# The bank of the attention denominators is drawn from three PSUM banks instead of seven

**Trace summary.** How to read it: one execution, slowest core, us unless ns; L and a number is a source line. 1 busy time by engine, 2 the same in 40 slices (tenths; PEclk the granted TensorE clock), 3 DMA queues, 4 the chain that set the end, 5 groups by cost and what they waited for, 6 DMA issues and landing times.

```text
span 2358.3 us, 74773 instructions
## 1 busy us (share of the span) xinstructions
PE 2272.6 (96%) x32578; PEld 1767.1 (75%) x32578; DVE 1932.4 (82%) x3346; ACT 1425.8 (60%) x2267; POOL 810.8 (34%) x864
## 2 busy tenths in 40 slices
PE   3999999999999999999999999999999999999995
PEld 2777777777777777777777777777777777777774
DVE  6679888888888889888889888879888889887766
ACT  5556657556556556657566657556657566657554
POOL 5233233333233333233333233333233333233222
PEclk7999999999999999999999999999999999999997
DMA  5001101111111111112111101111111111101111
GB/s 175 20 20 38 53 24 57 56 56 37 40 37 56 56 56 38 51 25 56 56 56 38 56 21 56 55 56 37 53 23 56 56 56 38 56 21 39 38 38 37
DMA packets 49656, 111.52 MB, mean 47 GB/s; under 512 B 8241, under 2 KB 10289, under 8 KB 45234
## 3 DMA queue, kind: packets, MB, share of 16 engines
q1 hardware_dynamic: 49330, 106.74, 15.3%
HBM read 72.12 MB, written 34.60 MB: 45 GB/s over the span
## 4 chain that ended last, share of the span: by engine, by line
PE 94%; DVE 2%; issue 1%; SPq 1%; ACT 0%; DMA 0%; POOL 0%; DVEq 0%; ACTq 0%; POOLq 0%
PE bank L1011 39%; PE att L1011 24%; PE att L1127 6%; PE att L1152 6%; PE att L1040 6%; PE att L1069 3%; PE bank L1078 2%; PE att L1143 2%; PE bank L1115 2%; PE bank L1163 1%; PE bank L1069 1%; DVE acc_psum L717 1%; PE att L1095 1%; PE bank L1095 1%; DMA qT<-in_L_attn_w_attn_dram 0%
## 5 line engine op out<-in xcount | busy, mean ns | idle before, releaser
L458 ACT ACTIVATE xhat<-res,nmr,rstd 128x512 f32<-128x512 f32 x384 | 302.6, 809 | 361.8 <-DVE nmr L687 290.6
L475 ACT ACTIVATE ffr<-ffs,b1c,w1c 128x512 f32<-128x512 f32 (+2 forms) x544 | 424.4, 805 | 19.6 <-DVE acc_psum L717 13.3
L717 DVE SCALAR_TENSOR_TENSOR acc_psum<-ffr,w2c,acc_psum 128x512 f32<-128x512 f32 (+2 forms) x510 | 378.8, 743 | 48.6 <-ACT ffr L475 27.3
L371 POOL TENSOR_SCALAR_AFFINE_SELECT A<-A 128x512 f32<-128x512 f32 x256 | 156.6, 635 | 711.2 <-ACT A L435 711.2
L360 POOL TENSOR_TENSOR res<-res,hbout 128x512 f32<-128x512 f32 x256 | 351.8, 1391 | 4.0 <-ACT xhat L458 3.4
L679 DVE BATCH_NORM_STATS2 st<-res 128x6 f32<-128x512 f32 x384 | 260.6, 679 | 16.4 <-DMA res<-in_L_attn_x_dram 10.8
L367 POOL TENSOR_TENSOR A<-qT,A 128x512 f32<-128x512 f32 x128 | 165.2, 1294 | 240.2 <-DVE zc L762 116.4
L1011 PE MATMUL att<-xh,wa_h 128*128 128x512 f32 x584 | 233.4, 400 | 1.9 <-DVE xl L696 1.9
L1011 PE MATMUL att<-xl,wa_h 128*128 128x512 f32 x584 | 231.3, 396 | 0.0
L1011 PE MATMUL att<-xh,wa_l 128*128 128x512 f32 x584 | 231.2, 396 | 0.0
L338 POOL TENSOR_SCALAR nmr<-mv 128x4 f32<-128x4 f32 x96 | 21.9, 228 | 555.4 <-DVE mv L681 555.4
(11 more groups left out here) (142 smaller groups left out, 5149.1 us busy)
## 6 DMA issues: line engine op xcount, KB each, us to landing
xf<-scratch SPq DMA_DIRECT2D x128, 256.0 KB, 4.5
res<-in_L_attn_x_dram SPq DMA_DIRECT2D x31, 1024.0 KB, 5.3
out_dram<-res SPq DMA_DIRECT2D x31, 1024.0 KB, 5.7
scratch<-rden SPq DMA_DIRECT2D x128, 8.0 KB, 1.7
res<-in_L_attn_x_dram SPq DMA_DIRECT2D x4, 256.0 KB, 3.1
kT<-in_L_attn_w_attn_dram SPq DMA_DIRECT2D x1, 1024.0 KB, 5.5
qT<-in_L_attn_w_attn_dram SPq DMA_DIRECT2D x1, 1024.0 KB, 11.0
v<-in_L_attn_w_attn_dram SPq DMA_DIRECT2D x1, 1024.0 KB, 14.3
```

The source lines that it names most:

```text
L371: eng.affine_select(out=A[:, h, :, :], in_=A[:, h, :, :], compare_op=ALU.is_ge, fill=0.0, base=0, pattern=[[0, 4], [1, P]], channel_multip ...
L458: eng.activation(xhat[t % 2][:, :], res[b % SLOTS][:, t, :], ACT.Identity, bias=nmr[:, n, b % 2, t:t + 1], scale=rstd[:, n, b % 2, t:t + 1 ...
L475: eng.activation(ffr[i % 2][p, w], ffs[p, w], ACT.Relu, bias=b1c[p, i:i + 1], scale=w1c[p, i:i + 1]).then_inc(s_hr, 1)
L717: eng.scalar_tensor_tensor(psum[p, w], r[p, w], w2c[p, i:i + 1], psum[p, w], ALU.mult, ALU.add).then_inc(s_hm, 1)
```

**Old kernel.**

| | before |
|---|---|
| time, median of 3 | 2358.32 us |
| the profiled execution: its own time, its span | 2360.11 us, 2358.3 us |
| granted TensorE clock, mean of the span | 0.985 |
| TensorE (PE) busy | 2272.6 us, 96% |
| VectorE (DVE) busy | 1932.4 us, 82% |
| ScalarE (ACT) busy | 1425.8 us, 60% |
| GpSimd (POOL) busy | 810.8 us, 34% |
| chain that ended last | PE 94%, DVE 2%, issue 1%, the DMA queue 1% |
| L768, `rden<-att` / `rden<-bank` | 16 / 16 times, 290 / 291 ns |

**Task.**

```python
x = x + 0.5 * ffn(layernorm(x))
x = x + attention(layernorm(x))
x = x + 0.5 * ffn(layernorm(x))

def ffn(x):                                   # M = 64, INNER = 16
    s = x @ Win + bin_
    h = relu(s[..., None] * W1 + b1)          # 16 hidden values for each of 64
    g = einsum('btmh,mh->btm', h, W2) + b2
    return g @ Wout + bout

def attention(x):                             # 16 heads of 32
    q, k, v = split(x @ w_attn)
    q, k = elu(q) + 1, elu(k) + 1
    for t in time:                            # S and z run along the sequence
        S = S + k[t] outer v[t];  z = z + k[t]
        y[t] = (q[t] @ S) / (sum(q[t] * z) + 1e-6)   # the denominator
    return y @ w_proj
```

**Change tried.**

`den` leaves the list of products that may take any of seven banks and is given a bank of `RING` alone. Its place in the order of gifts stays, and so does every instruction; what changes is which bank it and the products after it lie in, and with that which semaphore values are waited for.

```diff
         for j in range(NB + 2):
-            give(ATT + RING, ("k", j, 0), ..., ("v", j, 0), ("key", j, 0), ("den", j, 0))
+            give(ATT + RING, ("k", j, 0), ..., ("v", j, 0), ("key", j, 0))
+            give(RING, ("den", j, 0))
             if on(j - 1) or on(j + 2):
                 give_all("in", j, 0)
             give(ATT + RING, ("v", j, 1))
```

More of the change, by code:

```diff
@@ L220, in macaron_kernel @@
         for j in range(NB + 2):
-            give(ATT + RING, ("k", j, 0), ("k", j, 1), ("q", j, 0), ("q", j, 1), ("k", j, 2), ("k", j, 3), ("q", j, 2), ("q", j, 3), ("v", j, 0), ("key", j, 0), ("den", j, 0))
+            give(ATT + RING, ("k", j, 0), ("k", j, 1), ("q", j, 0), ("q", j, 1), ("k", j, 2), ("k", j, 3), ("q", j, 2), ("q", j, 3), ("v", j, 0), ("key", j, 0))
+            give(RING, ("den", j, 0))
             if on(j - 1) or on(j + 2):
```

**Outcome.** The edit hardly moved the run time (-0.33%).

The kernel after takes 2351.86 us (median of 7 runs, 2349.77 to 2353.26), the kernel before 2358.93 us (median of 7 runs, 2355.48 to 2362.89): 7.07 us less. The ratio is 0.9967, with a 95% interval of 0.9957 to 0.9978, which is 5.2 to 10.1 us. The change makes the kernel faster, by 0.3%.

The account below looks back on a forecast made before the run. The prediction took TensorE to bound the kernel (94% of the chain that ended last); 2358.3 less 7.7 us of removed waits gave 2350.6 us, 8 in 10 between 2347.8 and 2354.3.

Parts of the forecast that it names:

- What the change takes away: Before ff_in in the 16 odd blocks: TensorE's wait for VectorE's read at L768 goes, 7.1 us in 16 waits.
- The even blocks as a control: Even blocks, den already in the ring: block 2 takes 1.01 us from den to ff_in, block 3 1.49; odd should match.
- The size, 7.7 us: Den to ff_in in odd blocks: 1.49 less 1.01 is 0.48 us, times 16 is 7.7 us saved.
- no new wait: Bank waits around den and the second v product: both banks free in time, 1.14 us ahead for den; no wait added.
- The gain reaches the end: Whole kernel: TensorE hardly waits elsewhere, so the 7.7 us should reach the end, 2350.6 us.
- The way to the other side: Den in 16 blocks: VectorE's late elu of the last q holds it back 1 us each, 16 against 8 gained: 2366 us.

**Why the prediction was right, and what it sized wrong.**

**What the change takes away: right.** The forecast was that the odd blocks lose their wait for VectorE's read of the denominators. In these 16 blocks the denominators' matmuls (`den`) wrote one of the four banks (`att`) that the feed-forward's input product (`ff_in`) needs all at once, and TensorE, which sets the kernel's time, stood idle until VectorE had read them out. With den in one of the other three banks TensorE goes on, and the read runs beside it. This is the main cause of the 7.07 us (2358.93 to 2351.86). The number that shows it: with the change in place and that wait alone put back, the kernel took 2358.63 us, 0.9994 of the kernel before, and TensorE waited 7.1 us in 16 waits, as it did before the change. With den in an `att` bank in all 32 blocks, TensorE waited 13.7 us in 32 waits, and the kernel took 2366.41 us against 2360.54.

**The even blocks as a control: right.** Den had one of the other three banks in them already, and they took 1.01 us from den's first matmul to that of ff_in. The odd blocks, 1.49 before (two of them more), take 1.01 after.

The Trainium skill, "PSUM — Partial Sum Buffer", section "PSUM bank collisions raise a hardware error", asks for PSUM to be guarded by the bank (and the 32-partition quadrant) and not by the address, so the wait before could not simply be dropped; no run here tried that. Another bank takes away the need for it, and the trace agrees with that much: in block 3 ff_in starts at 306.17 us and the read of den's bank begins at 306.31, side by side, and the read takes 0.29 us as before.

**The size, 7.7 us: a little too small as an account of the step.** It was block 3's 0.48 us (1.49 less 1.01) times 16. In the trace the step gives 8.24 us, since two of the 16 blocks are dearer: 1.80 us in block 1 and 1.70 in block 31, where the rest have 1.49 or 1.50. In these two, further waits of ff_in are recorded behind that for the read, about 0.11 us each. The mis-sized term is "0.48 times 16"; by the trace it is 0.48 times 14 and 0.79 and 0.69 for these two, 8.2. The listed wait of 7.1 us, which the prediction called close, is smaller still, for a reason worth knowing: it counts from the modelled end of den's last matmul. In block 3 den is drawn until 305.85 and the wait is 0.41 us; but in an even block ff_in starts 0.07 us before that modelled end (235.25, against 234.24 plus 1.08). 0.41 and 0.07 are the 0.48, and 16 times 0.07 is the 1.1 us between 7.1 and 8.2. The distance between two starts misses nothing of this kind. The measured 7.07 us of the medians, 5.2 to 10.1 by the interval, holds all three figures and can't choose among them; the 8.24 is the trace's.

**What it puts in its place, "no new wait": right.** The forecast named two places where one could arise. Den's new bank was last read, in most odd blocks, by VectorE's elu of the last q product; in block 3 that ended 1.14 us before den (304.02 against 305.16), the same margin as before, and in all 16 odd blocks it is 1.14 to 1.16. And the second v product takes over the bank of the first, whose eviction ended at 305.87, ahead of ff_in at 306.17. TensorE has no wait that the kernel before did not have.

**The gain reaches the end: right.** TensorE is busy 97% of the span, the other engines 82% at most. They follow it and do not hold it, so what it saves in a block is not taken back in the next: in the traces the kernel after gains 10.1 us from ff_in of block 1 to ff_in of block 31, of which 7.5 are this step and 3.1 the two stalls named below, and all else takes back 0.4.

**The way to the other side did not come:** it was that VectorE would come later to that elu once TensorE ran ahead, and hold den back. The margin of 1.14 us is untouched.

**Left out of the forecast:** single stalls of TensorE of 1 to 2 us, which the profile ascribes to "issue". The profile before has one in block 6 and one in block 20; the profile after has none in block 20 and a shorter one in block 6. The one in block 20 makes 2.1 of the 10.3 us between the two profiled spans, where the medians lie 7.07 apart.

**What to carry to other kernels.**

Where a product that takes several PSUM banks at once comes straight behind a small product that another engine has to read, keep the small one out of those banks; a rule such as "the bank given out longest ago" doesn't see that, because it counts gifts and not time. Look for it in blocks that differ only in their banks: the time from the start of one product to the start of the next, in the one kind and in the other, is the price. Before work is put in between to cover such a wait, look at what that work had been separating: here six matmuls were moved from between the two halves of ff_in to ahead of it, which covered the wait, and it cost four times as much (32 us of new stops against 8.24).

**What the runs showed of the hardware that was not expected.**

With six 512-column matmuls moved from between the two halves of ff_in to ahead of it, 256 small matmuls (32x128 through 32x64) stand in a row, and TensorE doesn't get through them without a stop. In the kernel before the two halves stand apart, and from 100 us on no step from one matmul to the next within them is over 0.14 us. With this swap TensorE stops once in each of the 29 blocks that have all 256, after 162 to 165 of them, and the next starts 1.0 to 1.8 us after the one before. Blocks 0, 30 and 31, which have only 128 of them, do not stop. The waits of the two swapped kernels, the one made from before first; one of the 30 in each stands in the first 100 us, where the kernel before has one too (2.4 us); the other 29 are these stops:

```profile
PE att L1040 <- issue: 34.0, 30, 2.0
```

```profile
PE att L1041 <- issue: 33.0, 30, 1.5
```

Without the first one they add up to 32.1 and 31.8 us. Against the kernel before, 32.1 less the 8.24 that the wait for `rden` had cost there is 24, near the 22.4 us that the swapped kernel lost (2382.94 less 2360.54). "Issue" means that the profile shows nothing that TensorE waited for. The DMA records do: the queue that carries instructions moves blocks of 16,384 bytes, and the matmul behind a stop starts 1.3 to 1.6 us after such a block has landed. This holds for every one of the 29 in either kernel, and the next block then lands 2.0 to 2.6 us after it:

```
swap on the kernel before: step between starts, first start behind the stop,
end of the 16 KB instruction transfer before it and of the one after, against that start (us)
block 1   1.56   171.43   -1.49   +2.48
block 2   1.55   242.93   -1.48   +2.46
block 3   1.12   314.37   -1.44   +2.06
```

For comparison, one 16 KB block lands in each 9 us of the span on average (257 in 2358.3 us, in the kernel before), so chance can't put one there each time. The single stalls of the kernel before in blocks 6 and 20 look the same (steps of 1.62 and 2.10 us, blocks landed 1.59 and 1.58 us before they ended).

A count in the traces points the same way. Number TensorE's recorded instructions (matmuls, weight loads and waits) in order of start, from 0. The matmul behind each of the 29 stops, in either kernel, then has a number that leaves 193 when it is divided by 256, while its place in the row changes (163rd and 165th in one kernel, 164th and 166th in the other). So does that behind the stop in the first 100 us, the 221st of its row, and the single stalls in blocks 6 and 20 are at 193 and 194. The kernel before has 65,823 such instructions and 257 landed blocks, which is about 256 to a block: the stops come at one and the same place of a block of instructions. The 29 by themselves would prove little, as each lies 2048 instructions (8 times 256) behind the last; the stops at other places of a row, and the single stalls in other lines, are what bears it out.

The Trainium skill, "Runtime: NRT & Kernel Launch", section "Instruction fetch mechanics", says that the sequencer fetches its instructions by DMA in 16 KiB blocks, and that the cost of going from one block to the next is mostly hidden. The size agrees with the 16,384 bytes here. That it is mostly hidden agrees with the kernels before and after, where "issue" stalls at this place show four times (6.4 us) and three times (3.1 us); it does not hold for the row of 256 small matmuls, at about 16 ns each (162 in 2.61 us), where TensorE stopped in each of 29 blocks. That the fetch is the cause is argued from the time of the landings and the place of the stops; no run changed the fetch alone.
